# One 8 KB row a partition for x transposed and four weight blocks, a second for the rest, the opening's steps placed anew, and the maxima over experts later

## The chip, the cores and the metric

The kernel runs on all 8 cores of one Trainium2 chip. Each core computes one of the 8 batch rows (512 tokens of 256 features) from start to end, and the cores exchange nothing. The metric is the device time in microseconds of the slowest core.

## The reference, cut to what matters

Two layers of one transformer block: differential attention with 16 heads (two softmaxes a head, the second subtracted with a weight `lam`), and a soft mixture of 8 experts with 128 slots each. Both are followed by a residual and a layer norm. Everything is float32.

```
Q, K, V = (X @ W.T split in 16 heads of 32) ; Q1, Q2 = split(Q) ; K1, K2 = split(K)
lam  = exp(sum(lq1*lk1)) - exp(sum(lq2*lk2)) + 0.8
attn = softmax(causal(Q1 K1^T / 4)) - lam * softmax(causal(Q2 K2^T / 4))
O    = attn @ V ; O = O / rms(O) * rms_scale * 0.2 ; x = layernorm(X + O @ Wo.T)

xn = rmsnorm(x) ; sn = rmsnorm(slot_embeds)            # 8 experts x 128 slots
logits   = xn @ sn^T
dispatch = softmax over tokens ; combine = softmax over all slots
slots = dispatch^T xn ; h = gelu(slots @ w1 + b1) ; eo = h @ w2 + b2
x = layernorm(x + combine @ eo)
```

## The kernel before, in words

Each engine runs one long stream of instructions in program order, and semaphores tie the streams together. The order of the attention phase is one list, `ORDER`, made by `attention_order`. Every engine walks the whole list and takes the steps that it has a part in. The backbone is the list of 80 score units ("S", head, unit), five to a head. Three are put up front. After that each index n adds the score unit n+3 and the step ("E", head, unit) of unit n: VectorE takes the row minima of the negated scores (the maxima of the scores, L1066 and L1070), and ScalarE the exponentials (L840). All other steps carry a position: a step at 6.9 is placed behind the E step of index 6. Positions are written out by hand in `HEAD_STEPS` (once a head), `GROUP_STEPS` (once a group of four heads), `QK_STEPS` and `OPENING` (once). `AHEAD` lists what comes before the first score unit.

The steps that matter here are these.

- Q0, Q1, Q2, QK (L543): four matmuls that project x to Q (b=0) or K (b=1) of one group. QH (ScalarE, L811) and QL (VectorE, L1026, L1029) split the result into a high and a low part in `stage`.
- For the group of heads 0 to 3, both parts go by small DMAs from `stage` into `q_stack` and `k_stack` (`copy_rows`, L443), some issued by ScalarE's queue and some by SyncE's. Scores of head h wait for its six Q copies and three K copies (`head_in`).
- V0, V1, V2, V (L552) and VE (ScalarE, L828): the values of one block of 128 tokens.
- SS (VectorE, L1036 to L1044): casts of the mask and the identity to bf16, then the squares of the slot embeddings, eight instructions. GpSimd then normalizes the slots (L938, L940), and SN and SE transpose them.
- LD, LA, LP, LR: the weights `lam`; LA has an exponential on ScalarE (L832) and a product on VectorE (L1052).
- CR, CW, CD: the second softmax's weights and their product with the probabilities, CD partly on GpSimd (L949). T and TE: transposes of the probabilities (L604) and their eviction (L848, L1076).

The inputs of the opening arrive so: SyncE loads the weight blocks of group 0 (`w_qk[:, 0]`, 256 KB, 2 KB a partition, L449) and ScalarE's queue x transposed (`x_t`, 512 KB, 4 KB a partition, L796). Both queues then wait until the two have landed. After that SyncE issues the other weight blocks (768 KB), the mask, `lam_in` and the identity; ScalarE issues the slots (1 MB), `w_v` (512 KB) and `slot_gamma`. SyncE runs the copies of `copy_rows` behind these.

In the second phase the list `MIX` orders the experts. In iteration i of its first loop come, each for its expert: L (TensorE, six matmuls of logits, L696 to L701), LM (VectorE, maximum over the tokens, L1170), LE (ScalarE, exponential and copy, L878, L880), LN (VectorE, reciprocal and product, L1174, L1175), TD (TensorE, four transposes, L708), TH (ScalarE, L883), TL (VectorE, L1180) and MX (VectorE, running maximum over experts for the softmax `combine`, L1203). Only the transposes CM (L763) read the final maximum; they stand behind the second expert matmul of expert 0. SL is the matmul into the slots (L725 to L727), SC its eviction (L887, L1184), H and EO the expert's two matmuls (L743; L754 to L756), W and HS the splits of w2 and h (L918, L1197; L902, L1190).

```
for i in range(E + 3):
    MIX += [(kind, i - lag) for kind, lag in (("L", 0), ("LM", 0), ("LE", 0), ("LN", 1), ("TD", 2), ("TH", 2),
                                              ("TL", 3), ("MX", 2)) if 0 <= i - lag < E]
    MIX += {E - 1: [("SL", 0)], E: [("SC", 0)], E + 1: [("H", 0)]}.get(i, [])
MIX += [("W", 0), ("G", 0), ("SL", 1), ("HS", 0), ("SC", 1)]
```

## Time and profile before

| | us |
|---|---|
| median of 3 runs | 244.4 (242.68 to 244.66) |
| the profiled execution's own time | 243.49 |
| its span on the slowest core, core 2 | 241.5 |
| spans of all cores | 237.2 to 241.5 |
| TensorE matmul busy | 216.0 (89%) |
| VectorE busy | 179.5 (74%) |
| ScalarE busy | 165.6 (69%) |
| GpSimd busy | 78.5 (33%) |

The execution's own time is 2.0 us more than the span of its slowest core. Its profile runs from 0 to 241.5 us: the opening until about 37 us, attention until about 137, the logits and slots of the experts until about 165, and the expert matmuls and the final norm after that. Busy shares are means over these very different stretches.

### The profile page before, as it was taken

How to read it: one execution, taken by the hardware profiler on the slowest of the kernel's cores; microseconds unless marked ns; L12 is line 12 of the kernel's file. 1: busy time of each engine (PE TensorE's matmuls, PEld its weight loads, DVE VectorE, ACT ScalarE, POOL GpSimd, SP SyncE). 2: the span in 40 equal slices, each digit the busy share in tenths (PEclk: the TensorE clock that was granted, in tenths of full speed). 3: DMA queues.
4: the chain of work that ended last, by engine and by line, in shares of the span. 5: the costliest groups of instructions: out<-in, count | busy, mean ns of one | idle time of the engine just before them, and what ended most of it. 6: DMA issues, size and time to landing. Idle time of an engine off the chain costs nothing.

```text
span 241.5 us, 4499 instructions; the slowest of 8 cores (237.2 to 241.5 us)
## 1 busy us (share of the span) xinstructions
PE 216.0 (89%) x1594; PEld 185.4 (77%) x1594; DVE 179.5 (74%) x390; ACT 165.6 (69%) x462; POOL 78.5 (33%) x100
## 2 busy tenths in 40 slices
PE   0849599999899999999899889898999999999990
PEld 0636388888776688777788777677899999999990
DVE  0016839889999978998844778987278999968655
ACT  0301768999999887997853149647688799999200
POOL 9301711102224165417543280000000049297004
PEclk9999889999999979999999999999999999999998
DMA  5698218969419994000199910000078998000002
GB/s 116 152 303 172 62 50 239 238 192 198 156 27 147 296 350 151 1 3 1 43 284 316 342 62 0 1 3 0 3 198 288 308 304 299 0 3 0 0 3 87
DMA packets 10918, 32.58 MB, mean 135 GB/s; under 512 B 2320, under 2 KB 3216, under 8 KB 8592
## 3 DMA queue, kind: packets, MB, share of 16 engines
q1 hardware_dynamic: 9872, 29.67, 43.5%
q10 hardware_dynamic: 1024, 2.62, 3.6%
q8 instruction: 13, 0.21, 0.4%
q14 instruction: 9, 0.07, 0.1%
HBM read 27.04 MB, written 3.67 MB: 127 GB/s over the span
## 4 chain that ended last, share of the span: by engine, by line
PE 56%; DVE 14%; ACT 13%; DMA 7%; issue 5%; POOL 2%; SPq 0%; POOLq 0%; ACTq 0%; DVEq 0%
PE psum L743 12%; ACT prob L840 10%; PE psum L604 6%; DMA ident<-in_ident 5%; DVE neg_max L1070 4%; PE psum L755 3%; PE psum L754 3%; PE psum L756 3%; PE psum L579 3%; DMA x_t<-in_x_t 3%; PE psum L661 3%; PE psum L625 2%; PE psum L552 2%; PE psum L403 2%; PE psum L404 2%
## 5 line engine op out<-in xcount | busy, mean ns | idle before, releaser
L840 ACT ACTIVATE prob<-psum,neg_max 128x512 f32<-128x512 f32 (+3 forms) x128 | 67.3, 567 | 6.5 <-DVE neg_max L1070 6.4
L1070 DVE TENSOR_REDUCE neg_max<-psum 128x1 f32<-128x384 f32 (+1 forms) x96 | 44.2, 499 | 2.1 <-PE psum L589 1.6
L604 PE MATMUL psum<-ident,prob 128*128 128x128 f32 x320 | 44.0, 279 | 0.9 <-POOL prob L949 0.9
L579 PE MATMUL psum<-k_stack,q_stack 96*128 96x512 f32 (+3 forms) x128 | 39.1, 385 | 3.8 <-ACT prob L840 3.4
L604 PEld LDWEIGHTS psum<-ident,prob 128*128 128x128 f32 x320 | 36.9, 145 | 1.4 <-issue 1.0
L949 POOL TENSOR_TENSOR prob<-prob,weight 128x128 f32<-128x128 f32 (+1 forms) x32 | 15.7, 512 | 51.8 <-DVE weight L1085 51.7
L840 ACT ACTIVATION_READ_ACCUMULATOR prob<-psum,neg_max 128x1 f32 x128 | 31.5, 247 | 0.0
L579 PEld LDWEIGHTS psum<-k_stack,q_stack 96*128 96x128 f32 x128 | 22.1, 199 | 11.3 <-ACT prob L840 6.9
L743 PE MATMUL psum<-slots_t,w 128*128 128x128 f32 x256 | 30.0, 276 | 0.9 <-ACT slots_t L887 0.9
L743 PEld LDWEIGHTS psum<-slots_t,w 128*128 128x128 f32 x256 | 29.3, 192 | 1.2 <-issue 1.1
L543 PE MATMUL psum<-x_t,w_qk 128*128 128x256 f32 x64 | 18.2, 423 | 10.5 <-DMA x_t<-in_x_t 7.2
L1197 DVE TENSOR_TENSOR w_lo<-w,w_hi 128x1024 fp32r<-128x1024 f32 x16 | 21.5, 1383 | 2.8 <-ACT w_hi L918 2.7
L543 PEld LDWEIGHTS psum<-x_t,w_qk 128*128 128x128 f32 x64 | 12.9, 215 | 12.8 <-DMA x_t<-in_x_t 7.2
L848 ACT ACTIVATE attn_t<-psum 128x512 f32<-128x512 f32 (+1 forms) x33 | 17.5, 534 | 7.5 <-PE psum L604 7.4
L589 PE MATMUL psum<-mask_b,ident_b 128*128 128x256 bf16 (+1 forms) x80 | 21.6, 270 | 0.0
L918 ACT ACTIVATE w_hi<-w 128x1024 fp32r<-128x1024 f32 x16 | 16.0, 1049 | 4.5 <-PE psum L756 2.6
L754 PE MATMUL psum<-w_hi,h_hi 128*128 128x256 f32 x64 | 18.7, 292 | 0.0
L897 ACT ACTIVATE h_sb<-psum,b_sb 128x128 f32<-128x128 f32 x64 | 18.0, 364 | 0.3 <-PE psum L743 0.2
L755 PE MATMUL psum<-w_lo,h_hi 128*128 128x256 f32 x64 | 18.1, 283 | 0.0
L756 PE MATMUL psum<-w_hi,h_lo 128*128 128x256 f32 x64 | 18.1, 283 | 0.0
L1190 DVE TENSOR_TENSOR h_lo<-h_sb,h_hi 128x512 fp32r<-128x512 f32 x16 | 13.6, 873 | 5.3 <-ACT h_hi L902 5.3
L1001 POOL CAST comb_hi<-logits 128x512 fp32r<-128x512 f32 x8 | 7.9, 991 | 26.0 <-ACT logits L906 26.0
(143 smaller groups left out, 458.2 us busy)
## 6 DMA issues: line engine op xcount, KB each, us to landing
w<-in_w SPq DMA_DIRECT2D x16, 1024.0 KB, 10.7
qk_scr<-stage SPq DMA_DIRECT2D x12, 256.0 KB, 2.8
q_stack<-qk_scr SPq DMA_DIRECT2D x18, 128.0 KB, 4.0
k_stack<-qk_scr SPq DMA_DIRECT2D x9, 256.0 KB, 6.7
slot_raw<-in_slot ACTq DMA_DIRECT2D x1, 1024.0 KB, 9.4
b_sb<-in_b SPq DMA_DIRECT2D x1, 1024.0 KB, 10.3
w_qk<-in_w_qk SPq DMA_DIRECT2D x1, 768.0 KB, 9.0
x_t<-in_x_t ACTq DMA_DIRECT2D x1, 512.0 KB, 6.4
```

What stands on the lines that cost most here:

```text
L543: last = mm(misc_bank(n)[:, cols], w_qk[:, a, b, c, :], x_t[:, c, cols], start=c == 0, stop=c == DC - 1)
L579: mm(s_bank(n)[:, col:col + KEYS[qt]], q_stack[hg % 2][0:SR, branch, a % GH, P * qt:P * qt + P], k_stack[hg % 2][0:SR, a % GH, 0:KEYS[qt]] ...
L589: mm(out, ident_b[:], mask_b[:, 0:blocks, :], start=False, stop=True, skip_group_check=True)\
L604: last = mm(t_bank(n)[:, col + P * (qt - j):col + P * (qt - j) + P], prob[a % P_SLOTS][:, branch, P_COL[qt] + P * j:P_COL[qt] + P * j + P] ...
L743: last = mm(h_bank(n)[:, S * q:S * q + S], w1_sb[k][:, c, P * hc:P * hc + P], slots_t[:, c, S * e:S * e + S], start=c == 0, stop=c == DC - 1)
L754: mm(eo_bank(e), hi, w2_hi[e % 2][:, hc, :], start=hc == 0, stop=False)
L755: mm(eo_bank(e), hi, w2_lo[k][:, hc, :], start=False, stop=False)
L756: last = mm(eo_bank(e), lo, w2_hi[e % 2][:, hc, :], start=False, stop=hc == HC - 1)
L840: last = ac(prob[a % P_SLOTS][:, branch, P_COL[qt]:P_COL[qt] + KEYS[qt]], s_bank(n)[:, col:col + KEYS[qt]], ACT.Exp, scale=-1.0, bias=neg_ ...
L897: last = ac(h_sb[e % 2][:, hc, :], h_bank(n)[:, S * q:S * q + S], ACT.Gelu, bias=b1_sb[:, e, hc:hc + 1])
L1070: last = v.tensor_reduce(neg_max[:, a, branch, qt:qt + 1], s_bank(n)[:, col:col + KEYS[qt]], AX.X, ALU.min)
L1197: v.tensor_tensor(w2_lo[e % W_SLOTS][:, 4 * k:4 * k + 4, :], w2, w2_hi[e % 2][:, 4 * k:4 * k + 4, :].bitcast(F32), ALU.subtract).then_inc( ...
```

## The change

- The tensors `x_t`, `w_qk` and `w_v` become views of one tile, `inputs`. On the host, x transposed and the weight blocks of groups 0 and 1 (four blocks: Q and K of two groups) are laid out as one row of 8 KB a partition, `first` (1 MB, one copy a core). The blocks of groups 2 and 3 and `w_v` are a second row of 8 KB, `second` (1 MB).
- SyncE issues `first`, mask, `lam_in`, identity and `second` with no wait between them. ScalarE waits for `first` alone and then issues the slots and `slot_gamma`. TensorE waits for `second` ahead of the first V step and of the projections of group 2. The projections of group 1 no longer wait for a transfer of their own.
- SS is cut in three: MB (the two casts) stands where SS was; the squares come in two halves, at positions 1.4 and 4.6 among the first score units.
- LA moves from 0.2 to 1.4, LP from 1.0 to 3.5, LR from 5.5 to 6.0, and the V steps of tokens block 1 and the other positions by small amounts.
- MX leaves the loop: experts 1 to 3 come in iterations 8 to 10, 4 and 5 behind HS of expert 0, 6 and 7 behind the second SC.

```diff
-QK_STEPS = (("Q0", 1.2), ("Q1", 1.4), ("Q2", 1.7), ("QK", 4.5), ("QH", 6.1), ("QL", 8.0))
+QK_STEPS = (("Q0", 1.2), ("Q1", 1.3), ("Q2", 1.7), ("QK", 4.5), ("QH", 6.0), ("QL", 8.6))
-AHEAD = (("SS", 0, 0), ("LD", 0, 0), ("V0", 0, 0), ("V1", 0, 0), ("V2", 0, 0), ("V", 0, 0), ("VE", 0, 0))
-OPENING = (("LA", 0, 0, 0.2), ("LP", 0, 0, 1.0), ("LR", 0, 0, 5.5), ("V0", 1, 0, 0.7), ("V1", 1, 0, 3.2),
-           ("V2", 1, 0, 4.2), ("V", 1, 0, 5.0), ("VE", 1, 0, 6.9), ("QH", 1, 0, 7.0), ("V0", 2, 0, 5.2),
+AHEAD = (("MB", 0, 0), ("LD", 0, 0), ("V0", 0, 0), ("V1", 0, 0), ("V2", 0, 0), ("V", 0, 0), ("VE", 0, 0))
+OPENING = (("SS", 0, 0, 1.4), ("SS", 1, 0, 4.6), ("LA", 0, 0, 1.4), ("LP", 0, 0, 3.5), ("LR", 0, 0, 6.0),
+           ("V0", 1, 0, 1.1), ("V1", 1, 0, 2.4), ("V2", 1, 0, 4.2), ("V", 1, 0, 4.7), ("VE", 1, 0, 6.9),
...
-                                                      ("TL", 3), ("MX", 2)) if 0 <= i - lag < E]
-            MIX += {E - 1: [("SL", 0)], E: [("SC", 0)], E + 1: [("H", 0)]}.get(i, [])
-        MIX += [("W", 0), ("G", 0), ("SL", 1), ("HS", 0), ("SC", 1)]
+                                                      ("TL", 3)) if 0 <= i - lag < E]
+            MIX += {E - 1: [("SL", 0)], E: [("MX", 1), ("SC", 0)], E + 1: [("MX", 2), ("H", 0)], E + 2: [("MX", 3)]}.get(i, [])
+        MIX += [("W", 0), ("G", 0), ("SL", 1), ("HS", 0), ("MX", 4), ("MX", 5), ("SC", 1), ("MX", 6), ("MX", 7)]
...
-                sp.dma_start(w_qk[:, 0], t["w_qk"][:, 0]).then_inc(first_in, 16)
-                sp.wait_ge(first_in, 32)
-                sp.dma_start(w_qk[:, 1:], t["w_qk"][:, 1:]).then_inc(qk_in, 16)
+                sp.dma_start(inputs[:, 0:FIRST], t["first"]).then_inc(first_in, 16)
                 sp.dma_start(mask[:], t["mask"]).then_inc(mask_in, 16)
                 sp.dma_start(lam_in[:], t["lam_in"]).then_inc(lam_in_s, 16)
                 sp.dma_start(ident[:], t["ident"]).then_inc(ident_in, 16)
+                sp.dma_start(inputs[:, FIRST:], t["second"]).then_inc(second_in, 16)
...
-                act.dma_start(x_t[:], t["x_t"]).then_inc(first_in, 16)
-                act.wait_ge(first_in, 32)
-                for dst, name, s in ((slot_raw, "slot", slot_in), (w_v, "w_v", v_in),
-                                     (slot_gamma, "slot_gamma", slot_in)):
+                act.wait_ge(first_in, 16)
+                for dst, name, s in ((slot_raw, "slot", slot_in), (slot_gamma, "slot_gamma", slot_in)):
...
-                    elif kind == "SS":
+                    elif kind == "MB":
                         dve.wait_ge(mask_in, 16)
                         dve.wait_ge(ident_in, 16)
                         v.tensor_copy(ident_b[:], ident[:])
                         v.tensor_copy(mask_b[:], mask[:].unsqueeze(1).to_broadcast([P, 2, P])).then_inc(mask_ready, 1)
-                        dve.wait_ge(slot_in, 32)
-                        for e in range(E):
+                    elif kind == "SS":
+                        if a == 0:
+                            dve.wait_ge(slot_in, 32)
+                        for e in range(E // 2 * a, E // 2 * a + E // 2):
```

## Rows read from the trace of the kernel before

**Rows 1.** Cores: span and mean granted TensorE clock of two of the eight.
```profile
core 0: 237.2 us, clock 0.986
...
core 2: 241.5 us, clock 0.983
```

**Rows 2.** Chain that ended last, core 2, opening: start us, us, what.
```profile
0.74 6.42 DMA x_t<-in_x_t
...
8.50 11.00 DMA ident<-in_ident
...
20.03 0.33 DVE slot_prod L1040
```

**Rows 3.** Timeline of core 2, TensorE and ScalarE's queue before the first scores.
```profile
7.20 5.77 PE L543 MATMUL psum<-x_t,w_qk 128*128 128x256 f32 x16 [7.20 <-DMA x_t<-in_x_t]
...
14.89 1.16 ACTq L443 DMA_DIRECT2D k_stack<-stage  x2
...
16.26 3.72 PE L543 MATMUL psum<-x_t,w_qk 128*128 128x256 f32 x16 [3.29 <-DMA w_qk<-in_w_qk]
...
19.82 1.89 PE L552 MATMUL psum<-w_v,x_t 128*128 128x256 f32 x8
...
22.12 0.47 PE L579 MATMUL psum<-k_stack,q_stack 96*128 96x512 f32 x1 [0.41 <-DMA k_stack<-stage]
```

**Rows 4.** DMA issues of K copies, 15.6 to 15.7 and 27.7 to 28.3: KB, us to landing.
```profile
k_stack<-stage SPq DMA_DIRECT2D x1, 64.0 KB, 6.3
...
k_stack<-stage SPq DMA_DIRECT2D x2, 64.0 KB, 2.0
```

**Rows 5.** 1 MB expert weights of 8 KB rows, issued at 78 and at 117.7.
```profile
DMA to landing us min/median/max: 14.0/15.1/16.3
...
DMA to landing us min/median/max: 7.5/7.5/7.5
```

**Rows 6.** Timeline of core 2, 22 to 38 us: the first score units.
```profile
23.18 0.67 DVE L1070 TENSOR_REDUCE neg_max<-psum 128x1 f32<-128x512 f32 x1
...
24.78 1.09 DVE L1052 TENSOR_SCALAR lam_sel<-lam_in,lam_dot 32x16 f32<-32x16 f32 x1 [0.93 <-ACT lam_dot L832]
24.81 4.03 POOL L940 TENSOR_TENSOR slot_raw<-slot_raw,slot_sq 128x512 f32<-128x512 f32 x4
...
32.55 0.60 ACT L828 ACTIVATE v_sb<-psum 128x512 f32<-128x512 f32 x1 [1.20 <-PE psum L552]
...
37.04 0.58 ACT L840 ACTIVATE prob<-psum,neg_max 128x384 f32<-128x384 f32 x1 [1.52 <-DVE neg_max L1070]
```

**Rows 7.** Windows of core 2: us, busy by engine, PEclk, DMA share, GB/s.
```profile
30.00:32.00 2.00, 2.00 (x9) 1.63 (x9) 1.06 (x4) 1.35 (x5) 0.37 (x2) 0.53 0.00 0
```

**Rows 8.** Timeline of core 0, VectorE: its first maximum.
```profile
20.23 0.67 DVE L1070 TENSOR_REDUCE neg_max<-psum 128x1 f32<-128x512 f32 x1
```

**Rows 9.** Chain of core 2 in the loop over experts: start us, us, what.
```profile
152.06 0.68 DVE disp_lo L1180
152.74 0.60 DVE max_run L1203
```

**Rows 10.** Timeline of core 2 in that loop: first and last of four TD.
```profile
150.50 0.63 PE L708 MATMUL psum<-ident,e_disp 128*128 128x128 f32 x4 [0.23 <-DVE disp_lo L1180]
...
157.67 0.63 PE L708 MATMUL psum<-ident,e_disp 128*128 128x128 f32 x4 [0.36 <-DVE disp_lo L1180]
```

**Rows 11.** Timeline of ScalarE there: first and last instruction of one period.
```profile
151.59 0.69 ACT L878 ACTIVATE e_disp<-psum,disp_stat 128x512 f32<-128x512 f32 x1 [0.64 <-DVE disp_stat L1170]
...
152.74 0.60 ACT L883 ACTIVATE disp_hi<-psum 128x512 fp32r<-128x512 f32 x1
```

**Rows 12.** Behind the loop: VectorE's idle before W, CM in the chain, TensorE from 181.
```profile
176.09 2.36 DVE L1197 TENSOR_TENSOR w_lo<-w,w_hi 128x1024 fp32r<-128x1024 f32 x2 [0.46 <-ACT w_hi L918]
...
181.34 0.44 PE psum L763 x4
...
181.00:235.00 54.00, 54.00 (x465) 53.85 (x465) 44.61 (x65) 41.43 (x84) 20.31 (x16) 1.00 0.42 135
```

35 lines of the change are left out of this document (20 added, 15 removed), and 9 rows, old and new, of the table OPENING.

## The prediction

> **What bounds the kernel now.** I read the cores first, then the chain of work that ended last, then the timeline around the places that the change touches, and last the transfers. The spans differ a good deal: core 2 needs 241.5 us and core 0 only 237.2, at nearly the same clock [rows 1]. The reader should keep that pair in mind, because it is an experiment that the profile made by itself.
>
> Core 2's chain starts with two transfers: x transposed, landing 6.42 us after issue, then the identity, issued at 8.50 and landing at 19.50, eleven microseconds later [rows 2]. The identity is 64 KB. It takes that long because it stands behind 768 KB of weights in its queue while ScalarE's queue loads another 1.5 MB. Step SS waits for it, and everything in VectorE's stream behind SS waits too. The eight squares of SS start at 20.03 [rows 2] and the first maximum of the scores at 23.18 [rows 6], so 3.15 us of slot and `lam` work sit in front of the first softmax. TensorE started the first score unit at 22.12, when the last copy into the K stack had landed [rows 3]. It had also lost time before: the projections of group 1 waited for their weights until 16.26, 3.29 us idle [rows 3].
>
> From the first maximum to the ninth exponential group (unit 8, at 37.04) the engines take turns: VectorE idles 0.93 us for the exponential of `lam`, ScalarE idles 1.20 us for the values of token block 1 at 32.55, and 1.52 us for a maximum before 37.04 [rows 6]. TensorE runs at half its clock for most of the window from 30 to 32 us (granted share 0.53; 1.2 GHz is half of 2.4) [rows 7], after it had been waiting for exponentials. Behind that, attention keeps its engines in turn full, so I take a shift at 37 us to last.
>
> In the loop over experts the chain runs through VectorE. The running maximum holds 0.60 us of it in each period, beside 0.68 for `disp_lo` [rows 9]. Between the first and the fourth of the transposes TD 7.17 us pass, 2.39 a period [rows 10]. From 181 us TensorE has not one idle moment in 54.00 us [rows 12]: what is gained before it arrives at the end, and what is moved beside it is free if it is not late.
>
> **The first load.** Before, 768 KB on two queues landed at 7.16. Now 1 MB lands on one queue, and the first projection waits for all of it. A 1 MB load of 8 KB rows with more loads queued behind it landed after 7.5 us [rows 5]. The bounds are 6.42 us [rows 2], if longer rows make up for a third more bytes, and 14.0 [rows 5], from a load that had a full queue ahead. I take 7.5, the row whose queue was as empty: landing at 8.24, 1.1 us later than before. Here the trace's row for two smaller loads is 6.42 us. The Trainium skill (DMA: Bandwidth & Descriptors, "Anatomy of one DMA") gives 2.0 us plus the bytes at 436 GB/s for a load on GpSimd's path, an estimate of 3.8 us for 768 KB and 4.4 for 1 MB. The trace disagrees on the level; taken for the growth alone, 0.6 us instead of 1.1, it would make the sum 0.5 us lower.
>
> **Up to the first scores.** TensorE's projections of group 0 take 5.77 us and those of group 1 3.72 [rows 3]; with no wait between them (their weights are in `first`) and V of block 0 behind (1.89, its `second` lands well before, being next in the queue) TensorE is free at 8.24 + 5.77 + 3.72 + 1.89 = 19.6. The stacks: SyncE issued the K copy of head 0 near 15.7 and it landed 6.3 us later among the large loads; a quiet one takes 2.0 [rows 4]. All of that moves by 1.1, so issue at 16.8. The bounds are 18.8 and 23.1. The large loads are the same 3 MB, but none waits for a round trip any more and `second` is largely through before the copies begin, so I take 3.0 us, near the quiet row: 19.8. The first score unit thus starts at 19.8 instead of 22.12. It takes 0.47 us [rows 3] and the shorter mask matmul follows, so the first maximum is at about 20.5. VectorE is ready for it, since mask and identity land right behind `first` and MB is done before. Gain at the first maximum: 23.18 - 20.5 = 2.7 us.
>
> **What comes back.** The squares are not gone. Eight of them and their scaling, 2.95 us, now stand among the first maxima, and what queues behind them on VectorE is maxima, for which ScalarE waits. Against that, the first half fills the 0.93 us in which VectorE waited for the exponential of `lam`, as LA now stands behind it. TensorE gets its exponentials more slowly than its other work arrives, so V of block 1 is ready when ScalarE comes to it, and the 1.20 us go too. If TensorE is at half clock there as it was [rows 7], that last term stays lost. The way from the first maximum to unit 8 grows by 2.95 - 0.93 - 1.20 = 0.8. Net gain at unit 8: 2.7 - 0.8 = 1.9 us.
>
> GpSimd gets the squares later. Its slot products ended at 28.84, 5.7 us after the first maximum [rows 6]. Now they end about 7.6 (two halves, five maxima and `lam_sel`) + 5.8 behind 20.5, at 33.9. Their readers, and GpSimd's share of CD behind them, are first needed by the transposes behind unit 10, so not before 35.1, where unit 8 now is. The cover is 1.2 us or more; without it every microsecond would count. SyncE's queue only loses a wait. The other new positions change few places: on TensorE single score units pass a V, SN, RT or PV step, on VectorE OC and MR pass a maximum or a CW. Each is a swap of neighbours on engines that stay full. I take 0 for them, with 0.4 us to either side.
>
> **The maxima over experts.** Without MX VectorE's period is 2.39 - 0.60 = 1.79 us. ScalarE's work in a period goes from 151.59 to 153.34 [rows 11], 1.75. So neither holds it much longer; TensorE's six logit matmuls and four transposes, and the way from them through maximum, reciprocal, product and `disp_lo` back to the next TD, come next. TensorE alone waited 0.36 us a period [rows 10], which makes 2.03 the slow bound; ScalarE's 1.75 is the quick one. I take 1.93, between them. MX began with the iteration of the first of the four TD, so three periods gain: 3 x 0.46 = 1.4 us (1.1 to 1.9), and the slots' matmul, which follows the fourth TD at once, starts that much earlier. The maxima now stand where VectorE waits for TensorE or ScalarE. Tightest are experts 6 and 7: 1.2 us ahead of the split W, before which VectorE idled 0.46 [rows 12]. They make W 0.7 late, but EO of expert 1 comes behind the whole of EO 0, CM and H 2, microseconds later. CM itself was at 181.34 and stood behind 3 us of matmuls; the last maximum is done about 4 us before it.
>
> **The sum.** 1.9 + 1.4 = 3.3 us. Against the profiled execution's 243.49 that is 240.2; against the median 244.4, which lies 0.9 above it, 241.1. I take the middle, a base of 243.9 and a forecast of **240.6**.
>
> **The rivals.** *The gain carries in full and grows.* Core 0 had its transfers earlier and its first maximum at 20.23 [rows 8], 2.95 before core 2's, and its span is 4.3 us shorter [rows 1]. A shift of the opening does arrive at the end, and more than arrives at first. If the new opening acts like core 0's, it is worth 4.3, with the maxima 5.7: 238.2. Against it: core 0 had its squares ahead of the scores, as before. Chance 0.2.
>
> *The copies stay slow.* `second` and the slots, 2 MB, still flow between 8 and 16 us, just when the copies into the stacks are issued. Were they to land in half of the way between the two rows, after 4.2 us and more, the first maximum is at 21.7 and a half of the V wait stays too: the opening gives nothing but 0.2 us, and with the low end of the maxima (1.1) the time is about 242.7. Chance 0.22.
>
> *Slower: `first` shares its time with what is queued behind it.* Nothing holds `second` back any more: SyncE issues it less than 2 us behind `first`. If the engines don't serve them strictly in order, both land together. The row of 14.0 us [rows 5] gives the price: landing at 14.7, 6.5 us later than I take, and as everything hangs on it, 240.6 + 6.5 = 247.1. It decides from a landing of 3.3 us behind the forecast one, at 11.5. Against it: the load with 7.5 us had five more issued behind it. Chance 0.06.
>
> *The maxima save nothing*, because the round trip through three engines sets the period and not VectorE's sum: then only 1.9 is gained, 242.0. For it speaks TensorE's wait at each TD [rows 10], against it that VectorE had no gap between its instructions. Chance 0.07. The forecast keeps 0.45, with a range of its own from 239.4 to 241.9.
>
> **How the numbers follow.** About 1%, 2.4 us here, is what a measurement of this kernel can tell from no change. Below 242.0 lie the forecast, the quick rival and half of the rival without maxima: 0.7. Within 1% lie the slow copies and the rest: 0.24. Slower: 0.06. The range goes from 238.0, just under the quick rival, to 243.2, above the slow copies, and leaves out the shared load.
>
> **What would show it.** In the changed profile the identity should land near 9 us and not 19.5; the projections of group 1 should follow those of group 0 with no gap; the first score unit should start near 19.8, the first maximum near 20.5, unit 8's exponential near 35.1, and the period of the transposes TD should be near 1.93. The prediction is wrong if `first` lands beyond 10 us, if GpSimd's CD of head 0 holds up the first transposes, or if TensorE has a pause ahead of CM.

## The result, and the profile after

| | before | after |
|---|---|---|
| median, us | 244.29 (242.68 to 244.66, 4 runs) | 237.42 (235.57 to 238.16, 4 runs) |
| the profiled execution's own time | 243.49 | 237.95 |
| its span on the slowest core | 241.5 | 235.9 |
| spans of all cores | 237.2 to 241.5 | 231.8 to 235.9 |

The ratio is 0.972, with a 95% interval from 0.965 to 0.979. The kernel is 6.9 us faster by the medians, 3.3 had been forecast, and 237.4 lies under the range (238.0 to 243.2). The sign was right, and so were the two changes that the prediction priced, the loads and the maxima. The size was not, because more than half of the missing 3.6 us came from new positions that it had put at nothing. Here and below, times are medians over the runs in which neither die was disturbed, so a median quoted in an expectation can differ by a few tenths.

The cores of the kernel after (span, mean granted clock). Beside [rows 1], both the quick and the slow cores have moved down together.
```profile
core 0: 234.0 us, clock 0.986
core 1: 231.8 us, clock 0.992
core 2: 235.9 us, clock 0.962
```

The chain of core 2 in the opening, after (start us, us, what), answers [rows 2].
```profile
0.74 5.73 DMA inputs<-in_first
...
6.51 3.73 PE psum L546 x8
...
10.95 0.59 ACTq L447
...
18.56 0.61 ACTq L447
...
19.22 0.60 ACT v_sb L829
19.82 0.68 ACT prob L841 x2
```
The identity has left the chain. In its place stands ScalarE's own queue: it issues twelve small copies one after the other, some 0.6 us each, from 10.95 to 19.17, and the first exponential can't start before it is through: on each of the eight cores it starts 0.54 us after the end of the last issue, behind one eviction. The timeline of the same core (start us, us, engine, line, operation) answers [rows 3] and the first lines of [rows 6].
```profile
6.51 8.89 PE L546 MATMUL psum<-inputs 128*128 128x256 f32 x32 [6.51 <-DMA inputs<-in_first]
...
15.24 1.89 PE L555 MATMUL psum<-inputs 128*128 128x256 f32 x8
...
17.26 0.47 PE L582 MATMUL psum<-k_stack,q_stack 96*128 96x512 f32 x1
...
17.85 1.29 DVE L1075 TENSOR_REDUCE neg_max<-psum 128x1 f32<-128x512 f32 x2 [2.11 <-PE psum L592]
...
19.22 0.60 ACT L829 ACTIVATE v_sb<-psum 128x512 f32<-128x512 f32 x1 [5.12 <-issue]
...
19.71 0.68 ACT L841 ACTIVATE prob<-psum,neg_max 128x512 f32<-128x512 f32 x1
...
21.26 0.22 DVE L1057 TENSOR_SCALAR lam_sel<-lam_in,lam_dot 32x16 f32<-32x16 f32 x1 [0.75 <-ACT lam_dot L833]
```
The projections of both groups run in one piece with no idle (the trace counts two instructions for each float32 matmul). The first score unit starts at 17.26 where it was 22.12, the first maximum at 17.85 where it was 23.18. `lam_sel` takes 0.22 us and no longer 1.09: GpSimd's slot product, which started 0.03 us behind it [rows 6], now comes later. The transfers issued before 10 us and between 10 and 20 us (KB, median us to landing) answer [rows 4].
```profile
inputs<-in_first SPq DMA_DIRECT2D x1, 1024.0 KB, 5.7
inputs<-in_second SPq DMA_DIRECT2D x1, 1024.0 KB, 8.1
...
ident<-in_ident SPq DMA_DIRECT2D x1, 64.0 KB, 5.3
```
```profile
k_stack<-stage ACTq DMA_DIRECT2D x4, 64.0 KB, 2.1
k_stack<-stage SPq DMA_DIRECT2D x2, 64.0 KB, 2.2
```
Unit 8's exponential (forecast at 35.1) comes 4.5 us earlier than before [rows 6]; ScalarE's timeline:
```profile
27.75 0.60 ACT L829 ACTIVATE v_sb<-psum 128x512 f32<-128x512 f32 x1 [0.69 <-PE psum L555]
...
32.05 0.60 ACT L829 ACTIVATE v_sb<-psum 128x512 f32<-128x512 f32 x1 [1.82 <-PE psum L555]
32.55 0.58 ACT L841 ACTIVATE prob<-psum,neg_max 128x384 f32<-128x384 f32 x1
```
The first row is the eviction of token block 1: its wait fell from 1.20 us [rows 6] to 0.69. The second is that of block 2, which had not waited before and now waits 1.82 us. Such waits stand on cores 2, 4 and 6 alone; core 1 has neither. The windows of cores 2 and 1 say why (us, busy time of TensorE, its weight loads, VectorE, ScalarE, GpSimd; granted clock; DMA share; GB/s), beside [rows 7]:
```profile
22.00:24.00 2.00, 2.00 (x6) 1.04 (x5) 2.00 (x7) 1.83 (x9) 0.00 (x0) 0.50 0.40 88
...
28.00:30.00 2.00, 2.00 (x8) 1.64 (x7) 0.22 (x1) 2.00 (x7) 2.00 (x3) 0.50 0.16 36
```
```profile
22.00:24.00 2.00, 1.03 (x6) 0.71 (x6) 2.00 (x8) 2.00 (x9) 0.00 (x0) 1.00 0.31 72
...
28.00:30.00 2.00, 1.88 (x9) 1.35 (x8) 1.17 (x2) 1.73 (x5) 2.00 (x3) 1.00 0.25 93
```
Core 2 runs at 1.2 GHz from about 20 to 31 us, core 1 at 2.4 all along. What TensorE did before differs a little. With the first four score units done it waits for the first exponential, which waits for ScalarE's queue, first on core 2 and then on core 1:
```profile
20.54 0.79 PE L582 MATMUL psum<-k_stack,q_stack 96*128 96x256 f32 x2 [1.59 <-ACT prob L841]
```
```profile
20.14 0.51 PE L582 MATMUL psum<-k_stack,q_stack 96*128 96x256 f32 x2 [0.66 <-ACT prob L841]
```
Cores 2, 4 and 6, at half clock for ten microseconds, had idled 1.59, 1.48 and 1.62 us there, cores 1, 5 and 7, with none, 0.66, 0.65 and 1.43. Two more, cores 0 and 3, had a shorter stretch of half clock, with 1.60 and 0.67 us. How long the idle time is depends on how far the scores are ahead of ScalarE's queue, so on when the K copy lands.

The loop over experts: the third and the last of its six TD, then one of VectorE's maxima over the tokens, answer [rows 9] and [rows 10].
```profile
146.21 0.63 PE L711 MATMUL psum<-ident,e_disp 128*128 128x128 f32 x4 [0.22 <-DVE disp_lo L1185]
...
152.17 0.61 PE L711 MATMUL psum<-ident,e_disp 128*128 128x128 f32 x4
```
```profile
148.27 0.69 DVE L1175 TENSOR_REDUCE disp_stat<-psum 128x1 f32<-128x512 f32 x1 [0.36 <-PE psum L704]
```
5.96 us for three periods, 1.99 each, where 7.17 had been. Now TensorE waits for VectorE (0.22) and VectorE for TensorE (0.36) in every second period each; neither alone holds it. Behind the loop (answering [rows 12]) the split W follows the moved maxima with no idle time, CM comes at 175.80 in the chain, and from 174 us TensorE's 54.00 are full as before.
```profile
171.40 2.35 DVE L1202 TENSOR_TENSOR w_lo<-w,w_hi 128x1024 fp32r<-128x1024 f32 x2
```
```profile
174.00:228.00 54.00, 54.00 (x466) 53.85 (x465) 44.42 (x62) 42.28 (x86) 20.32 (x16) 1.00 0.43 143
```

**Where the time went.** The slowest core changes from run to run, so the table has the mean over the eight cores of the profiled execution: the first exponential, the first transposes of the probabilities (step T), the end of attention (first statistics of the norm), the first of the transposes TD to the slots' matmul, and the last norm's start.

| kernel | first exp. | first T | T to end of att. | TD to slots | last norm |
|---|---|---|---|---|---|
| before | 23.44 | 39.14 | 94.14 | 11.68 | 232.89 |
| after | 20.23 | 35.42 | 92.84 | 10.45 | 226.62 |
| gain | 3.2 | 3.7 | 1.3 | 1.2 | 6.3 |

Two of these were forecast (3.7, as 1.9, and 1.2, as 1.4). The 1.3 inside attention was forecast as 0. Of it 1.0 us shows on cores that keep their clock there (93.5 us before, 92.5 after); the rest is that four cores fell to half clock in that stretch before and two after.

### The profile page after: what moved, and what is told of

Read it like the earlier page. It is cut to its first block, busy times and chain, and to the rows that moved or that the text cites. A ratio compares the mean times of both kernels' runs of the same rounds, so it can differ in the third digit from the quotient of the medians.

```text
span 235.9 us, 4498 instructions; the slowest of 8 cores (231.8 to 235.9 us)
## 1 busy us (share of the span) xinstructions
PE 216.9 (92%) x1594; PEld 187.4 (79%) x1594; DVE 179.0 (76%) x390; ACT 166.0 (70%) x462; POOL 79.0 (33%) x100
## 4 chain that ended last, share of the span: by engine, by line
PE 61%; ACT 15%; DVE 9%; issue 5%; ACTq 3%; DMA 2%; POOL 2%; POOLq 0%
PE psum L746 12%; ACT prob L841 11%; PE psum L607 6%; PE psum L555 3%; PE psum L758 3%; PE psum L757 3%; PE psum L759 3%; PE psum L582 3%; ACTq L447 3%; DVE neg_max L1075 3%; PE psum L546 3%; PE psum L664 3%; DMA inputs<-in_first 2%; PE psum L628 2%; ACT attn_t L849 2%
## 5 line engine op out<-in xcount | busy, mean ns | idle before, releaser
L582 PE MATMUL psum<-k_stack,q_stack 96*128 96x512 f32 (+3 forms) x128 | 40.0, 393 | 2.9 <-ACT prob L841 2.5
L950 POOL TENSOR_TENSOR prob<-prob,weight 128x128 f32<-128x128 f32 (+1 forms) x32 | 15.8, 513 | 44.9 <-DVE weight L1090 44.7
L582 PEld LDWEIGHTS psum<-k_stack,q_stack 96*128 96x128 f32 x128 | 22.7, 203 | 8.3 <-ACT prob L841 4.7
L546 PE MATMUL psum<-inputs 128*128 128x256 f32 x64 | 17.8, 413 | 6.5 <-DMA inputs<-in_first 6.5
L849 ACT ACTIVATE attn_t<-psum 128x512 f32<-128x512 f32 (+1 forms) x33 | 17.4, 531 | 7.7 <-PE psum L607 7.4
L546 PEld LDWEIGHTS psum<-inputs 128*128 128x128 f32 x64 | 12.5, 211 | 8.0 <-DMA inputs<-in_first 6.5
```

Source lines behind the costliest of these rows:

```text
L546: last = mm(misc_bank(n)[:, cols], w_qk[:, a, b, c, :], x_t[:, c, cols], start=c == 0, stop=c == DC - 1)
L582: mm(s_bank(n)[:, col:col + KEYS[qt]], q_stack[hg % 2][0:SR, branch, a % GH, P * qt:P * qt + P], k_stack[hg % 2][0:SR, a % GH, 0:KEYS[qt]] ...
L849: ac(attn_t[a % AT_SLOTS][:, T_AT[b]:T_AT[b] + T_SIZE[b]], t_bank(n)[:, 0:T_SIZE[b]], ACT.Copy).then_inc(trans_free[n % 2], 1)
```

## The experiments

Each kernel is built from the one before or the one after. Time and ratio are those of the slowest core, the ratio against the kernel before on the same chip. "Mean span" is the mean of all cores' spans over all the executions that the time is taken from; it is 233.4 (232.7 to 233.9 by execution) in the kernel after and 240.0 to 240.5 in the kernel before, by set of runs. The last four columns are means over the cores of one profiled execution, as above.

| kernel | time, us | ratio (95%) | mean span | first exp. | first T | T to end of att. | last norm |
|---|---|---|---|---|---|---|---|
| a1_maxima | 242.80 | 0.993 (0.991 to 0.996) | 239.1 | 23.02 | 38.32 | 94.14 | 230.82 |
| a2_load | 241.22 | 0.986 (0.982 to 0.990) | 237.4 | 20.55 | 36.54 | 93.76 | 229.90 |
| a3_squares_ahead | 238.96 | 0.978 (0.974 to 0.982) | 234.5 | 20.33 | 35.51 | 92.80 | 226.68 |
| a4_old_group | 238.36 | 0.976 (0.972 to 0.980) | 234.8 | 20.27 | 34.95 | 93.64 | 226.95 |
| b2_second_waits | 238.49 | 0.981 (0.973 to 0.989) | 234.5 | 21.50 | 36.08 | 92.48 | 226.91 |
| b3_two_tensors | 237.77 | 0.973 (0.969 to 0.976) | 233.6 | 20.73 | 35.35 | 92.63 | 226.35 |
| b4_clock_fill | 238.20 | 0.976 (0.971 to 0.980) | 234.9 | 20.44 | 36.99 | 92.42 | 227.78 |
| b5_pool_issue | 238.70 | 0.976 (0.972 to 0.979) | 235.2 | 20.69 | 36.36 | 92.61 | 227.34 |
| c1_fill_light | 236.24 | 0.969 (0.966 to 0.972) | 233.4 | 20.05 | 35.20 | 92.60 | 226.17 |
| c2_lam_old | 237.68 | 0.978 (0.972 to 0.984) | 234.9 | 20.29 | 36.84 | 92.78 | 227.98 |
| c3_old_group_wait | 235.69 | 0.968 (0.965 to 0.970) | 232.7 | 20.30 | 34.65 | 92.19 | 225.20 |
| c4_wait | 235.24 | 0.967 (0.963 to 0.972) | 232.6 | 20.14 | 34.48 | 92.24 | 225.09 |
| d1_before_wait | 242.09 | 0.992 (0.988 to 0.996) | 238.3 | 22.85 | 38.31 | 92.16 | 230.07 |
| d2_load_lam | 241.03 | 0.986 (0.981 to 0.991) | 237.7 | 20.27 | 36.93 | 94.00 | 230.54 |
| d3_load_values | 239.68 | 0.982 (0.979 to 0.986) | 236.8 | 20.12 | 35.72 | 93.89 | 229.22 |
| d4_four_edits | 239.12 | (one run) | 235.0 | 20.25 | 37.06 | 92.16 | 227.59 |
| e1_values_alone | 239.82 | 0.981 (0.972 to 0.989) | 236.7 | 20.17 | 35.56 | 94.06 | 229.23 |
| e2_wait_fill | 237.05 | 0.970 (0.957 to 0.983) | 233.7 | 20.11 | 35.52 | 92.21 | 226.11 |

**The maxima alone.** Before, with `MIX` of the change.
```diff
-                                                      ("TL", 3), ("MX", 2)) if 0 <= i - lag < E]
+                                                      ("TL", 3)) if 0 <= i - lag < E]
...
```


> The kernel before with the maxima over experts moved and nothing else. My theory: only the stretch from the first of the transposes TD to the slots' matmul gets shorter, 11.7 to 10.4 us as between the two profiles, so about 1.2 us off, 243.0 if before runs at 244.3; all marks ahead of it stay. Rival (the shorter stretch in the changed kernel came from its earlier opening, say from weights or slots ready sooner): the stretch stays at 11.7 and the time at 244.3.

TD to the slots' matmul falls to 10.45, as in the whole change, and the mean span by 1.3 us, so this edit is worth 1.2 us and adds to the others unchanged.

**The loads alone.** After, with `MIX` and every position table of before, the squares right behind the casts.
```diff
-AHEAD = (("MB", 0, 0), ("LD", 0, 0),
+AHEAD = (("MB", 0, 0), ("SS", 0, 0), ("SS", 1, 0), ("LD", 0, 0),
...
```


> The changed kernel with only the loads left of the change: all orders are those of the kernel before (the eight squares whole, ahead of the first maximum), and the maxima over experts are back in the loop. My theory (the loads are nearly all of the opening's gain): first score unit at about 18.2 us on the mean of the cores (before 21.6, changed kernel 18.2), first exponential at most 0.5 us later than the changed kernel's 20.2, attention's end 3.5 to 4 us earlier than before (mean 133.3), time 240 to 240.5. Rival (the squares in front are the other half): the first maximum comes 3 us after the first score unit, attention ends only 1 to 1.5 us earlier than before, time 242.5 to 243.

The first T comes 2.6 us earlier and the mean span is 2.9 us shorter: more than the 1.9 of the forecast, which had the cut squares in it as well, and less than the 3.7 of the whole change. The rest must come from positions.

**The squares in one piece, and the old group positions.** Two single edits on the kernel after.
```diff
-OPENING = (("SS", 0, 0, 1.4), ("SS", 1, 0, 4.6), ("LA", 0, 0, 1.4),
+OPENING = (("LA", 0, 0, 1.4),   # SS 0 and SS 1 stand in AHEAD, behind MB
```


> The changed kernel with the two halves of the squares put together again, right behind the casts and ahead of the scores; all else as changed. Theory of my prediction (the halves among the maxima give 0.8 us back, against 2.8 us saved in front): the first maximum comes about 1 us later than in the changed kernel (18.8 on the mean), but ScalarE issues transfers until after 19 us anyway, so the first exponential stays at 20.2 and unit 8 comes up to 1 us earlier: 236.5 to 237.4. Rival (the splitting pays): VectorE's squares push the first exponential back by 1 us and more, 238.5 or above.


```diff
-GROUP_STEPS = (("PW", 0, 31.3), ("PV", 0, 31.7), ("PV", 1, 38.3), ...
+GROUP_STEPS = (("PW", 0, 31.6), ("PV", 0, 31.9), ("PV", 1, 39.2), ...
```


> The changed kernel with the group steps (values' product, its copies, mean squares) at their old positions; all else as changed. Between the two profiles the reciprocals of the heads show one step of 1.4 us between head 7 and head 8, where VectorE waited 0.45 us for a score unit and then its product with the weights took 1.79 us for a pair instead of 0.81, while GpSimd ran the low part of the slots; 0.3 to 0.4 us of it are lost again by head 10. Theory: the old positions bring that step back, attention ends 1.0 us later than in the changed kernel, 238.4. Rival: the step came from the opening's shift, then this kernel is within 0.3 us of the changed one.

Cutting the squares seems to do nothing in the two profiled executions (first T 35.51 beside 35.42), but these differ in luck: the profiled one is the slowest of the kernel after's four by mean span, and the quickest of a3's. Over all four of each the mean span is 234.0 to 234.9 with the squares in one piece and 232.7 to 233.9 with the halves. The halves so gain 1.1 us, and the time, 238.96, is where the rival had put it, though its reason, a later first exponential, is not seen (20.33).

The group positions are worth 0.8 us of the way from T to the end of attention (93.64 beside 92.84), 1.0 on cores that keep their clock, and 1.4 by mean span. The timeline of GpSimd and VectorE in a4_old_group, core 2, shows it at one place:
```profile
72.66 1.28 POOL L971 TENSOR_TENSOR sn_lo<-sn_t,sn_hi 128x512 fp32r<-128x512 f32 x1
72.76 1.79 DVE L1096 TENSOR_SCALAR prob<-prob,weight 128x512 f32<-128x512 f32 x2
```
The two products of CD take 1.79 us when GpSimd's split of the slots has started 0.10 earlier, and 0.81 in the kernel after, where they come first. So VectorE stands still for most of GpSimd's instruction. The Trainium skill (SBUF — State Buffer, "Who interferes with whom") says that VectorE, in the two-port modes that `tensor_scalar` can enter, and GpSimd share a port pair that one holds for a whole instruction while the other is blocked. The trace agrees to 0.2 us: VectorE's end at 74.55 is GpSimd's end, 73.94, and 0.61 of the pair's 0.81.

**The wait, with the old and with the new group positions.** GpSimd waits for VectorE's last product ahead of the slot splits NH and NL.
```diff
+                        pool.wait_ge(scaled, sum(x[0] == "CD" for x in ORDER[:ORDER.index((kind, a, b))]))
                         part = slice(512 * (a % 2), 512 * (a % 2) + 512)
```


> The kernel with the old group positions, and GpSimd's steps for the slots' high and low part wait until VectorE's product of the head before is done. There the pair of products took 1.79 us at head 7, as in the kernel before, and 0.99 at head 6, while GpSimd's instruction on the slots ran. Theory (VectorE's product cannot go on while GpSimd works in SBUF; the old position of a values' step is what made the two meet): the pair takes 0.81 us at head 7, and 0.8 to 1.0 us of the step between heads 7 and 8 is gone, time 237.5. Rival (the step is TensorE's order of work): the pair may be short, but head 8 comes no sooner, 238.4.

> The changed kernel with the same wait on GpSimd. Its pairs of products that took more than 0.81 us took 0.99, 1.18, 1.03 and 1.41. Theory: the first three get shorter, up to 0.6 us in all on an engine that is the bound there, time 236.9 to 237.4. Rival: GpSimd's later slots meet other instructions of VectorE instead, no gain, or 0.5 us lost.

With the wait the old and the new positions give the same: 92.19 and 92.24. The same place in c3_old_group_wait, core 2, now in the other order:
```profile
72.55 0.81 DVE L1097 TENSOR_SCALAR prob<-prob,weight 128x512 f32<-128x512 f32 x2
73.44 1.28 POOL L972 TENSOR_TENSOR sn_lo<-sn_t,sn_hi 128x512 fp32r<-128x512 f32 x1 [1.13 <-DVE prob L1097]
```
Their first T is also 0.3 to 0.9 us earlier than in their parents. The wait can't do that, as it first acts near 67 us; the clock did, by luck: in c4_wait's profiled execution no core was at half clock in the opening, in the kernel after's five were.

**The wait alone, in the kernel before.** The same line, nothing else.

> The kernel before with one edit: GpSimd waits for VectorE's product of the last CD step ahead of each of the group's slot splits (NH, NL). Theory (a GpSimd instruction that runs beside VectorE's product slows it, and the new group positions gain only by avoiding this): with the wait alone the way from the first transposes of the probabilities to the end of attention falls from 93.4 to 92.2 us on cores with a full clock, and the clock's fall near 84 us goes too; time 1.2 to 1.9 us below before, 242.2 to 242.9. Rival (the group positions gain by another way, and the wait helps only with the new loads): the way stays at 93.4 and the time within 0.5 us of before.

It gives 2.0 us: T to the end of attention is 92.16, and the mean span is shorter by as much. That is larger than the 1.0 us of one collision, but there were three. In the kernel before the pair of products takes 0.99, 1.79 and 1.03 us at heads 6, 7 and 10 on every core; with the wait it takes 0.81 at all three. That is 1.4 us less, where cores that keep their clock need 1.3 less (92.1 to 92.2 us for 93.4 to 93.5). The kernel after still has the 0.99 and the 1.03, 0.4 us, of which the wait gives it 0.3 back.

The rest of the 2.0 is the clock. In the kernel before four cores fall to half clock near 86 us and need 94.7 to 94.9 us; the other four need 93.4 to 93.5. In the kernel after two cores do (93.9, the others 92.5). Over all the profiles, 21 of 56 cores do with the old group positions, 9 of 64 with the new ones, and none of 40 with the wait (c3, c4, d1, d4, e2). Here are the windows of core 2, first of the kernel after, then of c4_wait:
```profile
82.00:84.00 2.00, 2.00 (x11) 1.91 (x11) 0.75 (x2) 1.63 (x7) 1.90 (x1) 0.50 0.99 356
```
```profile
82.00:84.00 2.00, 2.00 (x25) 1.09 (x23) 1.78 (x4) 2.00 (x9) 2.00 (x2) 1.00 0.95 336
```
11 of TensorE's instructions in two microseconds beside 25. A core whose clock falls there loses 1.3 us more. Why the wait prevents it is not shown: in the ten microseconds before that point TensorE's idle time, in pieces of 0.1 us and more, is 0.3 us on the cores of the kernel after that fall, on those that don't, and on all of c4_wait's.

**The place of lambda's exponential.** After, with LA, LP and LR where they had been, and the loads alone with these three at their new places.
```diff
-           ("LA", 0, 0, 1.4), ("LP", 0, 0, 3.5), ("LR", 0, 0, 6.0),
+           ("LA", 0, 0, 0.2), ("LP", 0, 0, 1.0), ("LR", 0, 0, 5.5),
```


> The changed kernel with the steps of lam (LA, LP, LR) at their old positions 0.2, 1.0 and 5.5. The kernel with the loads alone reached the first transposes at 36.5 us on the mean, the changed one and the one with the squares put together at 35.4 and 35.5; the new positions in the opening are what lies between. Theory (the old positions of lam make VectorE and TensorE wait for ScalarE's exponential between the first two maxima): first transposes 0.7 to 1.1 us later than 35.4, time 238.2. Rival (the values' steps make the difference): within 0.3 us of 35.4.

> The two loads of the change, all steps at their old positions except LA, LP and LR, which stand at their new ones (1.4, 3.5, 6.0); the squares all together behind the casts. Theory (the early LA makes VectorE wait for ScalarE's exponential, behind ScalarE's long run of DMA issues, and this is nearly all that the other opening positions are worth): the mean of the cores reaches the first transposes of the probabilities 1.0 to 1.4 us earlier than with the loads alone (36.5, so 35.1 to 35.5); time 239.9 to 240.4 where the loads alone gave 241.3. Rival (the values' positions carry it): the first transposes stay at 36.3 to 36.6 and the time at 241.0 to 241.4.

The first one loses 1.4 us at the first T, and on its core 2, at full clock, the way there from the first exponential is 15.8 us where it is 14.3. The timeline of that core shows why:
```profile
21.20 0.18 ACT L833 ACTIVATE lam_dot<-lam_dot 32x1 f32<-32x1 f32 x1
...
21.42 0.22 DVE L1057 TENSOR_SCALAR lam_sel<-lam_in,lam_dot 32x16 f32<-32x16 f32 x1 [1.85 <-ACT lam_dot L833]
21.57 0.67 DVE L1075 TENSOR_REDUCE neg_max<-psum 128x1 f32<-128x512 f32 x1
```
VectorE waits 1.85 us for an exponential that stands behind ScalarE's queue of copies, and all maxima behind it wait too. By mean span it loses 1.5 us. But the new place alone, in d2_load_lam, gives nothing (36.93 beside 36.54 for the loads alone, mean span 237.7 beside 237.4), against what I expected. With the squares ahead of the scores VectorE arrives later, and the early LA costs little. The two edits belong together: the cut squares cost without the late LA (c2) and gain 1.1 us with it (a3).

**The values' positions.** The loads with all new positions but LA, LP, LR and the group's, and then with the values' and slots' steps of `OPENING` alone.
```diff
-           ("V0", 1, 0, 0.7), ("V1", 1, 0, 3.2), ("V2", 1, 0, 4.2), ("V", 1, 0, 5.0), ...
+           ("V0", 1, 0, 1.1), ("V1", 1, 0, 2.4), ("V2", 1, 0, 4.2), ("V", 1, 0, 4.7), ...
```


> The two loads of the change, with all the new positions of the opening, of the heads and of the projections except those of LA, LP and LR, which stay at 0.2, 1.0 and 5.5; group positions, squares and maxima as before. Theory (only the place of LA matters): first transposes of the probabilities at 36.3 to 36.8 as with the loads alone, time 241.0 to 241.5. Rival (the values' and the heads' positions carry the rest of the opening's gain): first transposes at 35.4, time about 240.2.

> The two loads of the change and the new positions of the opening's V, VE, QH, QL, SN and SE steps alone; LA, LP, LR, heads, groups, projections, squares and maxima as before. Theory (with the loads alone ScalarE idles 1.0 to 1.9 us near 29 us for the values of token block 1, whose matmuls run at half clock, and an earlier place of these matmuls takes that wait off): ScalarE's idle before this eviction at or under 0.75 us, first transposes of the probabilities at 35.6 to 35.9 on the mean of the cores, time 239.6 to 240.3. Rival (the heads' or the projections' positions do it): the idle stays above 1 us, first transposes at 36.4 or later, time 241.

Here lies another part of the opening: the first T comes at 35.72 and 35.56, 0.8 and 1.0 us earlier than with the loads alone. Of that 0.4 is an earlier first exponential, which no moved V step can bring about; the way from there to the first T is 0.4 and 0.6 us shorter, and the mean span 0.6 and 0.7. ScalarE's wait for the values of block 1 shows it, on core 2 of a2_load and of e1_values_alone:
```profile
29.99 0.60 ACT L828 ACTIVATE v_sb<-psum 128x512 f32<-128x512 f32 x1 [1.86 <-PE psum L554]
```
```profile
28.03 0.60 ACT L829 ACTIVATE v_sb<-psum 128x512 f32<-128x512 f32 x1 [0.98 <-PE psum L555]
```
Over the eight cores this wait is 1.01 to 1.86 us in the first kernel and 0.30 to 0.98 in the second; a wait of 0.40 to 1.36 for block 2 takes a part of it back. All cores of both were at half clock for part of this stretch. Where the clock stays full, old and new positions give the same way from the first exponential to the first T: 13.7 to 14.3 us on two cores of the kernel before and three of a1_maxima, 14.2 to 14.3 on three cores of the kernel after. That fits new places of V that pay by leaving room for matmuls at half clock; no run shows it by itself.

**Four edits without the rest.** Loads, new LA, the moved maxima and the wait, all other positions old.

> Four edits on the kernel before and no other: the two loads, LA, LP and LR at their new positions, the maxima over experts moved, and GpSimd's wait ahead of NH and NL. All other positions (values, heads, groups, projections) as before. Theory (the other positions are worth nothing once the wait is there): as fast as the whole change with the wait, 235.9 (235.4 to 236.6), the way from the first transposes to the end of attention 92.2. Rival (the other positions hold a gain of their own of 0.5 us or more): 236.8 or above.

The first T comes at 37.06, 1.6 later than after, in the one execution that there is: without the values' places and the cut squares the others don't carry the gain, and the theory that they were worth nothing falls. T to the end of attention is 92.16 all the same.

**The first load's form and order.** The 8 KB row as two tensors of 4 KB rows, the weights shared by all cores; and SyncE's wait and the order of before.
```diff
-                sp.dma_start(inputs[:, 0:FIRST], t["first"]).then_inc(first_in, 16)
+                sp.dma_start(inputs[:, 0:DC * N], t["x_t"]).then_inc(first_in, 16)
+                sp.dma_start(inputs[:, DC * N:FIRST], t["w_first"]).then_inc(first_in, 16)
...
```


> The changed kernel with the first row cut in two loads of 4 KB rows on the same queue, x transposed and the four weight blocks (these read by all cores from one place); all else as changed. Theory (1 MB takes the time of its bytes, whatever the rows): projections start within 0.3 us of the changed kernel's 7.15 on the mean, and the time stays. Rival (8 KB rows, or a copy of one's own of the weights, are what makes 1 MB no slower than the old 768 KB): they start 1 us later or more.


```diff
                 sp.dma_start(inputs[:, 0:FIRST], t["first"]).then_inc(first_in, 16)
+                sp.wait_ge(first_in, 16)
+                sp.dma_start(inputs[:, FIRST:], t["second"]).then_inc(second_in, 16)
```


> The changed kernel with the waits and the order of the old loads: SyncE waits for the first row, then issues the second, mask, lam_in and identity. Only the layout in two rows is left of the loads' change. My theory (the gain of the loads comes from having nothing wait a round trip, so that the transfers are through when the small copies into the stacks are issued): small copies land slower again, the identity near 14 us; first score unit at 19.5 to 20.5 us on the mean of the cores (changed kernel 18.2, before 21.6), time 238.5 to 239.5. Rival (the gain comes from the weights of group 1 in the first row, so that TensorE goes through): the first score unit stays within 0.5 us of 18.2 and the time within 0.5 of the changed kernel's.

The length of the rows does not matter (237.77, within the measurement of 237.42). The wait and the order do: the mean span is 1.1 us longer, and the first exponential 1.3 us later on the mean, near 20 us on four cores and near 23 on the others. One of each, cores 1 and 0 of b2_second_waits, transfers issued before 18 us:
```profile
inputs<-in_second SPq DMA_DIRECT2D x1, 1024.0 KB, 10.2
...
k_stack<-stage SPq DMA_DIRECT2D x2, 64.0 KB, 6.1
```
```profile
inputs<-in_second SPq DMA_DIRECT2D x1, 1024.0 KB, 7.5
...
k_stack<-stage SPq DMA_DIRECT2D x2, 64.0 KB, 2.3
```
The K copies take 6.1 us when `second` and the slots are still on their way (they land at 17.8, the copies are issued at 16.1 and 16.6), and 2.3 when these have landed, at 14.5. That is the 6.3 of [rows 4]: what the old order cost was these copies, not the first load.

**Keeping the clock, and emptying ScalarE's queue.** Filler matmuls on the identity ahead of score units 4, 5 and 6 (14, 4 and 8), only 8 ahead of unit 4, and 4 there with the wait; and head 1's six copies of ScalarE's queue issued by GpSimd.
```diff
+                KEEP = {("S", 0, 4): 14, ("S", 1, 0): 4, ("S", 1, 1): 8}   # c1: 8; e2: 4
...
+                        for _ in range(KEEP[(kind, a, b)]):
+                            mm(psum[:, bank, 0:P], ident[:], ident[:], start=True, stop=True)
```


> The changed kernel with matmuls of the identity into banks that are free put in TensorE's idle time: 14 ahead of score unit 4, 4 ahead of unit 5, 8 ahead of unit 6. Theory (the spread between cores, 33.6 to 37.2 us at the first transposes of probabilities, is the half clock that follows TensorE's idle time): no core runs at half clock between 20 and 30 us for long, all reach those transposes at 33.6 to 35, and the slowest core, and with it the time, falls by 1.5 to 2.5 us, to about 235.5. Rival (late transfers make the slow cores slow, the clock only looks like it): the time stays at 237.4.

> As the filled kernel, but with 8 matmuls ahead of score unit 4 only, where the changed kernel's TensorE waits 1.6 us for the first exponential. The filled kernel showed seven of eight cores without half clock between 20 and 36 us, yet all 2 us later at the first transposes than a core of the changed kernel that keeps its clock (35.8 against 33.6). Theory (the fillers ahead of units 5 and 6 were in the way, the clock is worth having): fewer cores at half clock than in the changed kernel, those that keep it at 33.6 to 34.5, time 236 to 237. Rival (any filler in front of a score unit costs what it takes): all cores 0.5 to 1 us later, time 238.

> The whole change, with GpSimd's wait ahead of NH and NL and with four filler matmuls on TensorE ahead of unit 4's scores. Eight fillers kept the clock full on every core but made the way from the first exponential to the first transposes 15.1 us where it is 14.3 at full clock without them. Theory (four keep the clock up at half of that price, and the wait holds its 0.6 us): clock 0.99 or more on all cores, way 14.7, time 235.4 to 236.0, the same as with the wait alone (235.92) within the measurement. Rival (four are too few and cost anyway): the clock halves on some cores and the time is 236.5 or more.


```diff
                             copy_rows(act, 1, 0, 0)
-                            copy_rows(act, 0, 1, 0)
-                            copy_rows(act, 1, 1, 0)
...
```


> The changed kernel with the six copies of head 1 that ScalarE's queue issues issued by GpSimd, which is idle then. In the changed kernel the first maximum is ready at 18.5 us, but ScalarE issues transfers until 19.2 and takes the first exponential only at 20.2 on the mean. Theory (these issues are the new bound of the opening): the first exponential comes at 19.3 to 19.6, TensorE's idle time ahead of score unit 4 shrinks by as much, time 236 to 236.8. Rival (GpSimd's copies of head 1 land later than score unit 5 needs them, or the chain is VectorE's anyway): first transposes of probabilities no earlier than 35.4 on the mean, time 237.4 or above.

Fillers in TensorE's idle time ahead of unit 4 keep all sixteen cores of c1_fill_light and e2_wait_fill at full clock past the first scores, so it is this idle time that the clock's fall follows. But with eight the way from the first exponential to the first T is 15.1 us on the mean. Without them it is 14.3 at full clock and 15.2 on the mean of the kernel after. They give back the mean (the mean span is that of the kernel after, 233.4) and take away the spread: the times of c1_fill_light lie between 235.7 and 236.7. Four fillers cost as much (15.4), and e2_wait_fill is slower than c4_wait. The 26 of b4_clock_fill cost more than the clock gives: 3.29 us stand ahead of unit 4, here on core 1.
```profile
18.92 3.29 PE L542 MATMUL psum<-ident 128*128 128x128 f32 x28
```
Copies from GpSimd are not the way either. ScalarE's queue is empty by 17.4 us, but more copies are on their way at once, and the K copies of SyncE's queue take 2.5 to 4.6 us where they took 2.1 to 3.0. The first exponential is 0.5 us later, as TensorE now waits for a K copy. Core 0 of b5_pool_issue:
```profile
19.80 0.47 PE L591 MATMUL psum<-k_stack,q_stack 96*128 96x512 f32 x1 [0.80 <-DMA k_stack<-stage]
```

**The best version** is c4_wait (or c3_old_group_wait, with the old group positions): 235.2 and 235.7 us, ratios 0.967 and 0.968. The ratios' intervals overlap the change's own, but T to the end of attention, 92.1 to 92.3 on every core, is lower than that of any core of the kernel after (92.5 or more). Their mean spans are 0.8 and 0.7 us shorter than the kernel after's; more than that can't be credited to the wait.

## Why the prediction missed: point by point

- **"The other new positions change few places ... I take 0 for them."** This is the step that failed. In attention the swap on GpSimd and VectorE was no swap of neighbours: it undid a collision of 1.0 us. The runs show 1.3 us there on the mean, 1.0 at full clock (a4, with c3, c4 and d1 for the cause). In the opening the values' places are worth 0.6 to 0.7 (d3, e1). I had read [rows 7], the half clock, and only asked whether it would take a gain back. The collision stood in the trace of before as well: [rows 6] has `lam_sel` at 1.09 us beside GpSimd's product, and I took the 1.09 for its price.
- **"The first load": 7.5 us, 1.1 later than before.** It took 5.7 on core 2, 6.4 on the mean of the cores, where the later of the two loads had taken 5.9: 0.5 later. With nothing queued behind it, in b2_second_waits, it lands 0.3 us earlier. The growth of 0.6 us that followed from the Trainium skill (DMA: Bandwidth & Descriptors, "Anatomy of one DMA") was the better term, though the level, 4.4, is not what the runs show.
- **"Up to the first scores": K copies in 3.0 us.** 2.2, near the quiet row [rows 4], because nothing waits for a round trip any more and `second` is through (b2 shows the other case). With the load, the first score unit came at 17.3 on core 2 and not at 19.8. On the mean of the cores the first maximum comes 4.0 us earlier than before, where 2.7 was the term: mis-sized by 1.3.
- **"What comes back": 0.8.** The way from the first maximum to unit 8 grew by just that on core 2, 14.70 beside 13.86, but by luck. On the mean of the cores it did not grow (13.67 beside 13.62), and what fills it is another item: ScalarE's queue of copies holds the first exponential, until 19.2 on core 2, which the trace of before hid behind the late first maximum. The wait of 1.20 us for the values of block 1 went on five cores and stayed at 0.7 on the three at half clock, where block 2 now waits too; the text had said that half clock would keep it. Nor do the halves among the maxima cost: in one piece ahead of them the squares are 1.1 us dearer (a3).
- **"The maxima": 1.4.** 1.2; the period is 1.99 us and not 1.93, between the two bounds that were set. W, CM and the end of the kernel behaved as described.
- **The rivals.** The quick case (238.2) was nearest, and for half of its reason: the opening carried in full. The slow copies were wrong in this kernel and right on half of the cores of b2_second_waits. The shared load didn't happen: `second`, issued 1.85 us behind `first` on core 2, landed more than 4 us after it on every core.
- **The signs of being wrong.** None of the three showed: `first` landed at 6.5 us on core 2, the first transposes had no wait for GpSimd, and TensorE had no pause ahead of CM. They guarded the terms that had been priced, and none stood by the one put at nothing.

In the profiled executions the last norm starts 6.3 us earlier: 3.7 in the opening, 1.3 in attention, 1.2 from the maxima and 0.1 between them. The forecast had 1.9, 0 and 1.4. The single edits give it by mean span, over all executions: loads 2.9, values' places 0.7, maxima 1.3, group positions 1.4, which makes 6.3 of 6.9; the cut squares with the late LA have the rest, and taking back the cut alone costs 1.1. What stays open is why the clock falls in attention on some cores and not on others whose TensorE does the same.

## What to carry to other kernels

Moving a step changes not only what it waits for but also which instruction of another engine it runs beside: before a reordering is costed at nothing, look for instructions of one form with two durations, and see what GpSimd does at the long ones. A small transfer on the critical path should be issued when the large ones have landed, and large ones should therefore be issued early and without waits between them. When an engine issues many transfers, its queue is work like any other, and the first compute step behind it should be placed by it.

## What the runs showed of the hardware

- VectorE stands still for a GpSimd instruction: a pair of products of 0.81 us takes 1.79 beside one GpSimd instruction of 1.28, which itself keeps its length; a `tensor_scalar` of 0.22 takes 1.09, though its record starts 0.03 us before GpSimd's.
- A copy of 64 KB within SBUF lands after 2.0 to 3.0 us in the kernel after, and after 4.1 to 7.1 when it is among the first four K copies of the kernel before, with large loads under way. Issuing one holds ScalarE's queue for 0.6 us.
- TensorE's clock falls to 1.2 GHz on some cores where it had waited for the first exponential, and one execution of one program has cores with none of it and cores with 10 us of it. The latter need 16.6 to 16.7 us from the first exponential to the first transposes, the former 14.2 to 14.3.
